# Twelve of forty embedding tables looked up on chip in a factorisation tower, with 56 gathers in place of 80

**Trace summary.** How to read it: one execution, slowest core, us unless ns; L and a number is a source line. 1 busy time by engine, 2 the same in 40 slices (tenths; PEclk the granted TensorE clock), 3 DMA queues, 4 the chain that set the end, 5 groups by cost and what they waited for, 6 DMA issues and landing times.

```text
span 194.0 us, 2251 instructions; the slowest of 8 cores (188.8 to 194.0 us)
## 1 busy us (share of the span) xinstructions
PE 130.2 (67%) x802; PEld 93.3 (48%) x802; DVE 69.8 (36%) x88; ACT 36.3 (19%) x198; POOL 75.8 (39%) x84
## 2 busy tenths in 40 slices
PE   0000021404697199899999886859849989999995
PEld 0000010101484059475668664338525938566994
DVE  0000001204324363449874000823357071969301
ACT  0000310110100100101282123010114350108111
POOL 3213145554443545435344455544444553000000
PEclk9999999999999655999999999655975796999999
DMA  6999610000000000000000000000000000000000
GB/s 119 260 300 315 155 27 10 8 9 7 10 7 14 7 7 10 7 14 7 10 8 14 10 10 9 8 10 10 7 10 10 10 10 7 5 0 3 0 0 3
DMA packets 6583, 7.02 MB, mean 36 GB/s; under 512 B 2574, under 2 KB 4496, under 8 KB 6572
## 3 DMA queue, kind: packets, MB, share of 16 engines
q1 hardware_dynamic: 3864, 5.49, 10.1%
q0 software_dynamic: 2560, 1.32, 4.6%
q10 hardware_dynamic: 148, 0.07, 0.1%
HBM read 6.87 MB, written 0.00 MB: 35 GB/s over the span
## 4 chain that ended last, share of the span: by engine, by line
DMA 35%; PE 22%; POOL 21%; issue 17%; DVE 2%; POOLq 0%; ACT 0%; DVEq 0%
DMA emb<-in_tbl,idx 34%; POOL emb L567 21%; PE sum_ps L726 9%; PE t_ps L774 8%; PE t_ps L736 3%; DVE prod_blk L702 2%; DMA idx<-in_ids 1%; PE t_ps L860 1%; POOLq L500 0%; PE side_ps L758 0%; PE t_ps L866 0%; ACT h2t L649 0%; ACT x_t L583 0%; ACT y_row L651 0%; PE side_ps L829 0%
## 5 line engine op out<-in xcount | busy, mean ns | idle before, releaser
L567 POOL DMA_INDIRECT emb<-in_tbl,idx x80 | 75.6, 945 | 88.4 <-DMA emb<-in_tbl,idx 67.2
L702 DVE TENSOR_TENSOR prod_blk<-t_ps,emb_e 128x640 f32<-128x640 f32 (+12 forms) x64 | 50.2, 820 | 107.7 <-PE t_ps L774 106.8
L774 PE MATMUL t_ps<-w,x_t 32*128 32x384 f32 (+13 forms) x304 | 57.8, 583 | 8.1 <-ACT x_t L583 4.8
L726 PEld LDWEIGHTS sum_ps<-ident,prod_blk 128*128 128x128 f32 x320 | 44.5, 167 | 11.3 <-issue 7.1
L726 PE MATMUL sum_ps<-ident,prod_blk 128*128 128x128 f32 x320 | 49.3, 319 | 0.3 <-ACT zt L597 0.3
L758 PE MATMUL side_ps<-ident,emb 128*128 128x128 f32 (+1 forms) x22 | 7.7, 351 | 50.2 <-DMA emb<-in_tbl,idx 44.8
L774 PEld LDWEIGHTS t_ps<-w,x_t 32*128 32x128 f32 x304 | 28.0, 230 | 25.0 <-issue 17.6
L758 PEld LDWEIGHTS side_ps<-ident,emb 128*128 128x128 f32 (+1 forms) x22 | 3.5, 158 | 56.1 <-issue 51.0
L590 ACT COPY emb_e<-emb 128x128 f32<-128x128 f32 (+1 forms) x22 | 9.2, 417 | 64.8 <-DMA emb<-in_tbl,idx 64.8
L607 ACT ACTIVATE prod_d<-prod_d 128x32 f32<-128x32 f32 x64 | 13.7, 216 | 10.4 <-DVE prod_d L702 10.4
L702 DVE TENSOR_TENSOR prod_d<-t_ps,emb 128x768 f32<-128x768 f32 (+3 forms) x12 | 11.0, 931 | 5.2 <-PE t_ps L774 3.0
(11 more groups left out here) (25 smaller groups left out, 14.9 us busy)
## 6 DMA issues: line engine op xcount, KB each, us to landing
w<-in_w_quads SPq DMA_DIRECT2D x10, 320.0 KB, 8.4
emb<-in_tbl,idx POOLq DMA_INDIRECT x80, 2.4
w<-in_w SPq DMA_DIRECT2D x5, 256.0 KB
w<-in_W_top SPq DMA_DIRECT2D x1, 512.0 KB, 6.9
w<-in_w SPq DMA_DIRECT2D x1, 212.0 KB
w<-in_w SPq DMA_DIRECT2D x1, 100.0 KB
ident<-in_ident ACTq DMA_DIRECT2D x1, 64.0 KB, 2.5
idx<-in_ids SPq DMA_DIRECT2D x2, 20.0 KB, 5.3
```

The lines of the kernel that those rows point to most:

```text
L567: pool.indirect_dma_start(out=emb[t][:, f * E:(f + 1) * E], out_offset=None, in_=tables[f], in_offset=bass.IndirectOffsetOnAxis(ap=idx[t][ ...
L702: dve.tensor_tensor(dst, tv, xj, ALU.mult).then_inc(prod_done, 1)
L726: m = pe.matmul(sum_ps[0:n, k % SUMS, :], blk_view(k)[:, e, 0:n], ident[:, :], start=(e == 0), stop=(e == E - 1), is_transpose=True)
L774: m = pe.matmul(t_ps[:, plan.slot["step", g], x * BANK:x * BANK + cols], x_t[row:row + E, t, i // QUADS, :], w[row:row + E, a:a + cols], s ...
```

**Timings so far.**

| what | value |
|---|---|
| time, median of 3 runs | 196.09 us (194.94 to 196.44) |
| profiled execution | 195.88 us, span of the slowest core 194.0 us (the cores: 188.8 to 194.0) |
| mean granted TensorE clock, slowest core | 0.894 of full speed |
| TensorE busy | 130.2 us (67%), weight loads 93.3 us |
| VectorE busy | 69.8 us (36%) |
| ScalarE busy | 36.3 us (19%) |
| GpSimd busy | 75.8 us (39%) |
| chain that ended last | DMA 35%, TensorE 22%, GpSimd 21%, issue 17%, VectorE 2% |
| the chain's DMA | 34% of the span is gathers into `emb` |
| software queue (gathers) | 2560 packets, 1.32 MB |
| bytes moved | 7.02 MB |

**Task.**

```python
e = jnp.stack([tbl_0[ids[:, 0]], ..., tbl_39[ids[:, 39]]], axis=1)   # (2048, 40, 32)
xi, xj = e[:, iidx, :], e[:, jidx, :]                                # 780 pairs
z = jnp.einsum('bpd,pde,bpe->bp', xi, bilinear_matrices, xj)
h = jnp.concatenate([z, dense_ctx], axis=1)                          # 796
h = jnp.maximum(h @ W_top1 + b_top1, 0.0)                            # 512
h = jnp.maximum(h @ W_top2 + b_top2, 0.0)                            # 256
y = h @ W_top3
```

**Change tried.** The twelve fields with tables of 1,000 rows become the last twelve in a new field order (`FIELDS`), and so the first that the kernel takes up in each tile. They aren't gathered. Their tables are loaded whole, as 125 partitions by 8 rows by 32 floats for each field (three loads of four fields). For each group of four such fields: TensorE spreads `id >> 3` of all 256 rows over 125 partitions by a product with a broadcast column of the identity (`cast`); VectorE compares that with the partition's number (`hot`); TensorE multiplies the one-hot columns with the table (`look`, 8 rows of 32 for each batch row, one PSUM slot); VectorE multiplies with a mask of `id & 7` (`pick`) and adds up the eight (`fold`) into `emb`. `cast` and `hot` are done once for both tiles, the others for each tile. The three PSUM slots are shared with the steps.

The 28 other fields of a tile are gathered, with two semaphores in place of three: gather k waits for gather k-2, and each fourth waits for all before it. The weight loads interleave with the three table loads for the first three pieces; each later piece waits for a gather (`LOAD_AFTER`). The order of the steps alternates between the pairs of fields of a group of four, which use different halves of the array's rows, and the scheduler has new constants for that (`BIAS`, `BOTH`) and for its priorities.

The diff, cut to its core:

```diff
@@ -47,11 +48,20 @@
 SUMS = 1
 GMAX = 4
 
-BURST = 3
+LANES = 2
+
+
+SMALL = (4, 9, 10, 14, 16, 23, 27, 32, 33, 35, 38, 39)
+FIELDS = [f for f in range(NF) if f not in SMALL] + list(SMALL)
+NL = len(SMALL)
+NFG = NF - NL
+LROWS, LEACH = 125, 8
+LW = LEACH * E
 
 
 GROUPS = [(f, 4) for f in range(NF - 4, 0, -4)] + [(2, 2), (0, 2)]
 NG = len(GROUPS)
+LG = NL // GMAX
...
@@ -104,60 +114,74 @@
 
     TWO_SLOTS = 7
 
+
+    FREES = {"cast": "hot", "look": "pick", "step": "mult"}
+    BIAS, BOTH = 2, 0.4
+
     ACT_D = ((2,), (1, 2))
     ACT_PAIRS = 3
...
@@ -245,15 +269,15 @@
 
 
         def gathered(t, q):
-            f, n = GROUPS[q]
-            return self.GATHER_AT + self.GATHER * (t * NF + NF - f)
+            return self.GATHER_AT + self.GATHER * (t * NFG + NFG - GROUPS[q][0])
+
         done = {}
 
         def when(what):
...
@@ -387,7 +425,8 @@
                             continue
                         ready = max(ready, t)
                     for e, ns_on in engines.items():
-                        found.setdefault(e, []).append((max(free[e], ready + self.SIGNAL), urgency, what, kind, ns_on))
+                        turn = self.BIAS if e == "pe" and rowed != (kind in ("step", "cast")) else 0
+                        found.setdefault(e, []).append((max(free[e], ready + self.SIGNAL), urgency + turn, what, kind, ns_on))
             picks = []
             for e, some in found.items():
                 first = min(x[0] for x in some)
...
@@ -397,13 +436,16 @@
             if e == "pe":
                 if start < self.WARM:
                     ns_on *= 2
-                if rowed != (kind == "step"):
+                if rowed != (kind in ("step", "cast")):
                     ns_on += self.SWITCH
-                    rowed = kind == "step"
+                    rowed = not rowed
+                elif kind == "step" and half != steps[what[1] % ns].half and start < free["pe"] + 100:
+                    ns_on *= self.BOTH
+                half = steps[what[1] % ns].half if kind == "step" else None
             free[e] = done[what] = start + ns_on
             self.order[e].append(what)
             head[kind] += 1
-            if kind == "step":
+            if kind in self.FREES:
                 if what == ("step", end - self.TWO_SLOTS):
...
@@ -497,13 +561,16 @@
 
         def wait_row(engine, k):
 
-            engine.wait_ge(row_landed[k % BURST], 16 * (k // BURST + 1))
+            engine.wait_ge(row_landed[k % LANES], 16 * (k // LANES + 1))
 
         def wait_group(engine, t, q):
 
+            if q < LG:
+                engine.wait_ge(folded, t * LG + q + 1)
+                return
             f, n = GROUPS[q]
-            k = t * NF + NF - f
-            for x in range(k - min(n, BURST), k):
+            k = t * NFG + NFG - f
+            for x in range(k - LANES, k):
                 wait_row(engine, x)
 
         def pairs_of(r, t, slot):
...
@@ -538,11 +605,24 @@
 
         @block.sync
         def _(sp):
-            sp.dma_start(idx[0][:, :], ids[0:P, :]).then_inc(idx_in[0], 16)
-            for x in range(NP):
+            def load_look(q):
+                a = (LG - 1 - q) * GMAX
+                sp.dma_start(look[0:LROWS, a:a + GMAX, :], args["tbl_look"][:, a:a + GMAX, :]).then_inc(look_in[q], 16)
+
+            def load_w(x):
                 sp.dma_start(w[:, x * PIECE:(x + 1) * PIECE],
                              args["w_quads"][:, x * PIECE:(x + 1) * PIECE]).then_inc(w_in[x], 16)
-            sp.dma_start(idx[1][:, :], ids[P:2 * P, :]).then_inc(idx_in[1], 16)
+
+            sp.dma_start(ids_t[:, :], args["ids_t"]).then_inc(ids_t_in, 16)
+            for t in range(TILES):
+                sp.dma_start(idx[t][:, :], ids[t * P:(t + 1) * P, :]).then_inc(idx_in[t], 16)
+            for q in range(LG):
+                load_look(q)
+                load_w(q)
+
+            for x in range(LG, NP):
+                wait_row(sp, plan.LOAD_AFTER * (x - LG))
+                load_w(x)
             zc = plan.z_dense - plan.zd
             for t in range(TILES):
                 sp.dma_start(z[t][:, zc:zc + DENSE], dense[t * P:(t + 1) * P, :]).then_inc(dense_in, 16)
...
@@ -556,23 +636,26 @@
 
         @block.gpsimd
         def _(pool):
-            for k in range(TILES * NF):
-                t, x = divmod(k, NF)
-                f = NF - 1 - x
+            for k in range(TILES * NFG):
+                t, x = divmod(k, NFG)
+                f = NFG - 1 - x
                 if x == 0:
                     pool.wait_ge(idx_in[t], 16)
-                if k and k % BURST == 0:
-                    for old in range(k - BURST, k):
-                        wait_row(pool, old)
+
+
+                ahead = 1 if k % GMAX == 0 else LANES
+                for old in range(max(k - LANES, 0), k - ahead + 1):
+                    wait_row(pool, old)
                 pool.indirect_dma_start(
                     out=emb[t][:, f * E:(f + 1) * E], out_offset=None, in_=tables[f],
                     in_offset=bass.IndirectOffsetOnAxis(ap=idx[t][:, f:f + 1], axis=0),
-                ).then_inc(row_landed[k % BURST], 16)
+                ).then_inc(row_landed[k % LANES], 16)
 
 
         @block.scalar
         def _(act):
             act.dma_start(ident[:, :], args["ident"]).then_inc(ident_in, 16)
+            act.dma_start(ramp[:, :], args["ramp"]).then_inc(ramp_in, 16)
             for what, *n in plan.order["act"]:
                 if what == "stack":
...
@@ -656,6 +739,22 @@
 
         @block.vector
         def _(dve):
+            dve.wait_ge(ids_t_in, 16)
+            dve.tensor_single_scalar(ids_up[:, :], ids_t[:, :], 3, op=ALU.logical_shift_right).then_inc(up_done, 1)
+            dve.wait_ge(up_done, 1)
+            dve.tensor_copy(row_no[:, :], ids_up[:, :]).then_inc(row_ready, 1)
+            dve.wait_ge(ramp_in, 16)
+            for t in range(TILES):
+                dve.wait_ge(idx_in[t], 16)
+                dve.tensor_single_scalar(idx_low[t][:, :], idx[t][:, NFG:NF], LEACH - 1,
+                                         op=ALU.bitwise_and).then_inc(low_done, 1)
+                dve.wait_ge(low_done, 2 * t + 1)
+                dve.tensor_copy(low[t][:, :], idx_low[t][:, :]).then_inc(low_done, 1)
+                dve.wait_ge(low_done, 2 * t + 2)
+                each = ramp[:, 1:1 + LEACH]
+                dve.tensor_tensor(mask[t][:, :, :], low[t][:, :].unsqueeze(2).broadcast_to([P, NL, LEACH]),
+                                  each.unsqueeze(1).broadcast_to([P, NL, LEACH]), ALU.is_equal).then_inc(mask_ready, 1)
+
 
             def reduce(g):
                 t, b = divmod(g, ns)
...
@@ -669,6 +768,34 @@
             for what, *n in plan.order["dve"]:
                 if what == "reduce":
                     reduce(n[0])
+                elif what == "hot":
+
+                    q, = n
+                    dve.wait_ge(cast_made, q + 1)
+                    dve.tensor_scalar(hot[0:LROWS, q, :], t_ps[0:LROWS, plan.slot["cast", q], :], ramp[0:LROWS, 0:1],
+                                      None, ALU.is_equal).then_inc(hot_done, 1)
+                elif what == "pick":
+
+                    t, q = n
+                    k = t * LG + q
+                    a = (LG - 1 - q) * GMAX
+                    dve.wait_ge(mask_ready, t + 1)
+                    dve.wait_ge(look_made, k + 1)
+                    if k:
+                        dve.wait_ge(folded, k)
+                    dve.tensor_tensor(
+                        masked[:, :].rearrange("p (n e) -> p n e", e=E),
+                        t_ps[:, plan.slot["look", t, q], :].rearrange("p (n e) -> p n e", e=E),
+                        mask[t][:, a:a + GMAX, :].rearrange("p f c -> p (f c)").unsqueeze(2).broadcast_to(
+                            [P, GMAX * LEACH, E]), ALU.mult).then_inc(picked, 1)
+                elif what == "fold":
+
+                    t, q = n
+                    f = GROUPS[q][0]
+                    dve.wait_ge(picked, t * LG + q + 1)
+                    dve.tensor_reduce(emb[t][:, f * E:(f + GMAX) * E].rearrange("p (f e) -> p f e", e=E),
+                                      masked[:, :].rearrange("p (f c e) -> p f e c", c=LEACH, e=E),
+                                      AX.X, ALU.add).then_inc(folded, 1)
                 else:
                     g, = n
                     t, s = divmod(g, ns)
...
@@ -741,11 +868,41 @@
             def wait_slot(what):
 
                 if plan.before[what]:
-                    pe.wait_ge(prod_done, plan.before[what][1] + 1)
+                    kind, *n = plan.before[what]
+                    if kind == "cast":
+                        pe.wait_ge(hot_done, n[0] + 1)
+                    elif kind == "look":
+                        pe.wait_ge(picked, n[0] * LG + n[1] + 1)
+                    else:
+                        pe.wait_ge(prod_done, n[0] + 1)
 
             groups = stages = 0
             for what, *n in plan.order["pe"]:
-                if what == "tr":
```

(180 more changed lines are left out.)

**Predicted.** Gathers and TensorE were taken to bound the kernel before, TensorE the one after: 25 us to the first looked-up fields, 114 of work and 18 of waits give 157, with 1 to 2 outside the span 158 us, range 146 to 174.

**After the run.** The edit saved 19.2% of the run time.

The kernel after takes 159.89 us (median of four executions, 159.73 to 161.67), the kernel before, measured beside it, 195.63 us. In all four executions cores 4 to 7 took over 1% longer than cores 0 to 3, so the ratio to the kernel before, 0.8076 with a 95% interval of 0.7992 to 0.816, is that of two further executions without this, 157.37 and 158.67 us (158.0 on average), and so it is somewhat lower than 159.89 over 195.63. The rows of after are those of core 0 in the first of the four (span 154.0 us, mean clock 0.911). The rows of before are of its slowest core, also core 0 (194.0 us, 0.894).

What follows compares the result with a forecast made beforehand.

Steps and rivals of the forecast that it cites:

- The rate of the gathers: GpSimd's gathers under the new waits: about 7.5 us for four, 1.87 each, so the rate stays.
- their end was put at 118 us: Gathers of the kernel after: 56 last 105 us and, with some 10 us of slower landings, end near 118 us.
- The claim that TensorE becomes the bound: Kernel after: with 24 of 80 gathers removed and 36 products added, TensorE becomes the bound, at 122 us of work.
- the last landing of before: Gathers of the kernel before: taken to end at 141.9 us, against near 118 us after the change.
- a tail of 52 us: TensorE after the last landing in the kernel before: the work left there takes 52 us.
- TensorE's busy time was put at 122 us: TensorE in the kernel after: 130 us busy lose about 16 by clock and 10 by overlap; 18 added, 122 us.
- its idle time at 35: TensorE in the kernel after: waits before the first looked-up fields near 25 us, then about 18 us for first-half gathers.
- The 36 added products: Lookup on TensorE: 36 products of 256 columns at 0.5 us each, 18 us added.
- 16 us of busy time were to come back from a higher clock: TensorE's 130 us busy: about 16 us lost if the clock stays up once it has no long waits.
- VectorE's `fold`: Lookup on VectorE: among 15 added operations of 1,024 elements at about 1.25 us, 19 us; only its place at the start matters.
- 17 us before the first field and 18 more of waits: Start of TensorE: first looked-up fields near 25 us, some 8 us of work before; about 18 us of waits remain.
- 10 us less busy time was estimated for the steps: Steps on TensorE: 10 us of the 57.8 us of products saved by halves that overlap.

**Why the prediction was right.**

**The main cause.** Twelve fields per tile no longer pass through the gathers, so the other fields arrive sooner and TensorE waits less. With 24 gathers taken from the kernel before and nothing else changed (plain loads in their place), it took 159.37 us, 0.8109 of the time of the kernel before, where the whole change gave 0.8076. In that run TensorE's idle time fell from 63.8 to 29.4 us and its busy time from 130.2 to 125.2. With the whole change it idles 16.5 us, but there the lookup's own 26.4 us of products fill part of the wait. Most of the gain comes from the first tile: with all gathers of the second tile made free, the kernel before still took 180.5 us, 14 us less, where the 24 gathers are worth 37.

**What held: direction and size.** 158 us were forecast, 146 to 174, and 159.89 measured. That the forecast came so close is luck in part, for two errors that are told below cancelled. The rate of the gathers was put at 1.87 us each and was 1.73 in steady flow; their end was put at 118 us, and the last is issued at 119.3, so it lands near 122. The claim that TensorE becomes the bound held: making the second tile's gathers free in the kernel after brought only 1.9 us, which isn't clear of the noise.

**What was wrong, the last landing of before.** The prediction took 141.9 us, where the chain of waits leaves the gathers, for the last landing, and from it a tail of 52 us. The timeline of GpSimd shows gathers until 163.4 us. The chain had gone over to TensorE, which was behind, while the gathers went on. The sum didn't rest on this number, but the picture did: it made the last landing look like the thing to move. Two runs speak against that. Other waits between the gathers, alone, issued the last one 6.3 us sooner and brought 0.9 us; and in the kernel after the end moves by 1.9 us when the second tile's gathers are gone. What counted most was how early TensorE got its first tile.

**Two terms that were mis-sized, and cancelled.** TensorE's busy time was put at 122 us (130 less 16 for the clock and 10 for the steps, and 18 for the lookup), its idle time at 35; measured on core 0 were 137.5 and 16.5.

The first comes from TensorE's clock. The 36 added products were put at 0.5 us each, 18 us, and took 26.4. The rows of the products with the tables (`look`) alone, in three stretches of core 0 (length, busy TensorE and weight loads, then clock, DMA share, GB/s), tell why:

```profile
11.60:15.50 3.90, 3.78 (x8) 2.52 (x8) 1.00 0.61 179
16.80:20.80 4.00, 1.99 (x8) 1.44 (x8) 1.00 0.49 172
23.30:27.20 3.90, 3.75 (x8) 2.52 (x8) 0.50 0.07 20
```

Eight records are four products. Four take 1.99 us, 0.50 each, as estimated, or 3.75 us, 0.94 each, at half the clock (0.50 is the level of 1.2 GHz). By the timeline 20 of the 36 ran the slow way: eight of the twelve that spread the ids (`cast`) and twelve of the 24 with the tables. The first line also warns of the column: it says 1.00, yet the products take twice as long; the engine had been waiting for `look` before, and had done only the eight casts since 3.1 us, at 7.16 us for 16 records. The Trainium skill, "TensorE: Matmul & The Clock Gate", Part 1, says that the clock starts at 1.2 GHz and that the trace's clock events on trn2 can't be trusted wholly; the 3.78 us under a clock of 1.00 agrees.

The same step holds the rest of the miss: 16 us of busy time were to come back from a higher clock. With the 24 gathers alone taken out, 5.0 came back; in the kernel after, 9.7 (130.2 and the added 26.4, less 9.4 of the steps, less 137.5). By the column the mean clock went from 0.894 to 0.911 only: 0.84 after 64 us became 0.95, but 1.00 in the first 64 us became 0.86. That 1.00 is no measure, though. In the kernel before, 16 records of steps of one shape (L774, 32x256) take as long under 1.00 as under 0.50:

```profile
50.40:54.00 3.60, 3.40 (x16) 1.80 (x16) 1.00 0.03 5
128.50:132.10 3.60, 3.41 (x16) 1.79 (x16) 0.50 0.09 14
```

So the early stretch of before was at the lower level too, at least there, and the mean of 0.894 is too high. VectorE's `fold`, which adds up the eight rows, was mis-sized as well (1,907 ns, not 1,250); that the elements added lie 32 apart may be the reason, but no run tested it.

The second is idle time. The prediction left 17 us before the first field and 18 more of waits; after, TensorE works on the lookup from 3.2 us on. That is the same event as the surplus of busy time: slow lookup products filled time in which the engine would have waited. Hence their price: with the whole lookup replaced by plain loads the kernel took 156.55 us, ratio 0.7927, so 26.4 us of TensorE and 22.5 of VectorE cost 2.9 us of time (about 1 to 5 by the intervals).

**The turns.** From halves of the array's rows that take turns, 10 us less busy time was estimated for the steps; the group went from 57.8 to 48.4 us. With the old order of steps put back in the kernel after, it took 165.51 us (0.8406) and the group 50.9 to 52.8 us on the two cores read. So the turns are a quarter to a half of the 9.4 us. The clock alone doesn't give the rest: with the 24 gathers taken out of the kernel before, the clock after 64 us was 0.94 (0.84 before, 0.95 after), and the group still took 57.6 us. What is left, the new order that the scheduler makes with its new constants above all, was not run alone, so that cause stays open. The time that the turns bring is 6.5 us by the ratios, some of it perhaps because the scheduler's priorities were set for the other order. The 3.6 us between the kernels before and after with plain loads in place of the twelve fields, which differ by turns, waits, paced loads and the scheduler's constants together, point to less. How the two add up exactly stays open.

**What to carry to other kernels.**

Where a chain of waits goes from transfers to an engine, look up in the timeline when the transfers really end; the chain only shows when they ceased to be waited for. When an engine idles at the start because its operands trickle in, extra work on that engine that shortens the stream can be nearly free, even when it takes longer than estimated: here 26.4 us of products (18 were estimated) cost 2.9 us and spared 24 gathers worth 37. And price added work that starts on an idle TensorE at the longer of the durations that the profile shows for such products, not at that of a busy stretch, and take the clock from durations where the clock column says 1.00 from the start.

**What the runs showed of the hardware.**

Gathers landed late while plain loads streamed. The chain of waits of after (start us, us, what), core 0:

```profile
4.54 7.25 DMA emb<-in_tbl,idx
...
49.25 2.25 DMA emb<-in_tbl,idx
...
52.25 5.85 DMA emb<-in_tbl,idx
...
58.36 5.43 DMA emb<-in_tbl,idx
```

An undisturbed landing is 2.25 us. At the start, under tables and weights, it was 7.25 (7.20 in the kernel before), and 5.85 and 5.43 where the weights of the layers come in. TensorE then stood idle for 5.3 us, until 65.1 us, for the last full group of the first tile. That the loads are the reason is argued from their time: the DMA engines were 0.79 busy from 52 to 58 us and 0.21 from 48 to 52. In the kernel before, where these loads are over by 32 us and that share is 0.05 to 0.07, most landings on the chain between 42 and 78 us took 2.2 to 2.5 us, but one took 4.11, so the loads may not be all of it. The kernel after with these loads moved wasn't run.
